# Two attentions and a mixture of experts on eight cores: key-side masks by GpSimd's select, the row of maxima by one product and a DMA, six single PSUM banks, a new order

## The diff under test

- Key-side masks: in place of the mask product, GpSimd's affine_select writes zeros into the corner of the exponentials of the diagonal tiles (128 x 2 x 128, two per key tile), and the products with the values wait for it.
- Row: one product of the eight columns of maxima with the diagonal gives 8 x 128; ScalarE copies it to SBUF and starts a DMA that lays it into the 97th row. The stacks are laid out by halves, so that the row of a pair and a half is contiguous.
- The ones in the keys' 97th row are written by ScalarE at the start, not by GpSimd after the first splits.
- PSUM: six single banks handed round; small steps (projections, values, statistics, rows) take one, tops, mixes and up-products take two neighbours.
- The values' weights are split before the second projection, and ORDER is another list: 40 products that nobody reads in place of 23.

```diff
-    "q5 w10 q6 t3 q2 t2 q1 t2 q3 t1 q1 t4 q2 t1 q1 t1 q1 t1 r1 t4 w4 r1 m1 w6 q1 m1 t1 m1 t3 m2 t2 m1 t1 m2 t1 m1 "
-    "t1 m1 r1 t1 m1 t3 m1 t1 m1 t2 m1 t2 m2 r1 n1 m1 t1 m2 t1 l1 m3 t1 m1 t5 m1 t1 m3 t1 r1 w2 t1 m1 t1 m2 t1 m1 "
...
-    "w1 l1 p3 x1 l1 x3 l1 x2 p3 x1 p1 l1 x3 l1 x6 l2 x39 "
+    "q5 w6 w4 q4 w2 q6 t2 q1 t1 q1 t3 q1 t2 q1 t2 q2 t3 q1 w2 q1 t2 w4 r1 t2 w3 t2 w1 r1 m1 t2 w6 t1 m1 t2 m3 t2 "
+    "m2 t2 m1 t1 m2 t1 m2 t1 r1 t3 m3 t1 m1 t1 r1 t3 n1 m1 t1 m1 t1 m1 t3 l1 m2 t2 m2 t2 m6 t1 m1 t1 m1 t3 m1 t1 "
+    "r1 t2 l1 r1 n1 m1 t1 m2 t2 l1 m2 t1 l1 m1 t1 m2 t2 l2 t1 m1 l1 t2 m1 r1 t1 m1 l1 t1 m1 t1 m1 t2 m1 t1 l1 m2 "
...
+    "l1 p1 x2 l1 x3 l1 x2 p1 x1 p1 l1 x2 l1 p1 x3 w4 l2 x39 "
...
-        out = [("stats",), ("weights", 0), ("gn",), ("split", 0), ("split", 1)] + self.qk(0, 0, 0)
-        out += self.qk(0, 0, 1) + [("weights", 1)] + v(0, 0, 1, 2, 3) + self.qk(0, 1, 0) + [("weights", 2)] + self.qk(0, 1, 1)
+        out = [("stats",), ("weights", 0), ("gn",), ("split", 0), ("split", 1)] + self.qk(0, 0, 0)[:1]
+        out += [("weights", 1)] + self.qk(0, 0, 0)[1:] + self.qk(0, 0, 1) + v(0, 0, 1, 2, 3) + self.qk(0, 1, 0) + [("weights", 2)] + self.qk(0, 1, 1)
...
+def crossed(s):
+
+    return s[1] == 1 and s[4] // 4 == s[3]
+
+
+N_CONSTS = 18
+SLOTS = 6
+
+SINGLE = ("gn", "qk", "v", "out", "lna", "lnm", "lnb", "lnr", "logits", "turn", "row")
...
-    return s[0] in SINGLE or s[0] in ("top", "row", "mix", "mixb")
+    return s[0] in SINGLE or s[0] in ("top", "mix", "mixb", "up")
...
-    uses = [0]
+    at = [0]
 
     def use(key):
-        add(f"slot{uses[0] % SLOTS}", key)
-        uses[0] += 1
+        n = 1 if key[0] in SINGLE else 2
+        if at[0] + n > SLOTS:
+            at[0] = 0
+        add(f"slot{at[0]}", key)
+        at[0] = (at[0] + n) % SLOTS
...
-        stacks = sb("stacks", [P, 2, CT, G, T], F32R)
-        q_st, k_st = stacks[:, 0, :, :, :], stacks[:, 1, :, :, :]
+        stacks = sb("stacks", [P, 2, CT, NH, G, HALF], F32R)
+        q_st, k_st = stacks[:, 0, :, :, :, :], stacks[:, 1, :, :, :, :]
...
-            pool.wait_ge(acts_lo, 2)
-            for g in range(CT):
-                if g > 0:
-                    pool.wait_ge(fills, g)
-                pool.memset(f(k_st[MID:MID + 1, g, :, :]), 1.0).then_inc(fills, 1)
-            pool.wait_ge(fills, CT)
             pool.memset(pad_sel[:], -1.0).then_inc(fills, 1)
-            pool.wait_ge(fills, CT + 1)
+            pool.wait_ge(fills, 1)
...
+                if s[0] in ("mix", "mixb") and crossed(s):
+                    kind, st, g, hf, k = s
+                    a = first(st, hf, k)
+                    e = 0 if kind == "mix" else 2
+                    read(s)
+                    corner = tile_of(s)[:, e:e + 2, a:a + P]
+                    pool.affine_select(out=corner, in_=corner, compare_op=ALU.is_ge, fill=0.0, base=0,
+                                       pattern=[[0, 2], [1, P]], channel_multiplier=-1).then_inc(clipped, 1)
...
-                read(s)
-                read(("mixb",) + s[1:])
+                if crossed(s):
+                    pe.wait_ge(clipped, no["clip"][("mixb",) + s[1:]])
+                else:
+                    read(s)
+                    read(("mixb",) + s[1:])
...
-                    acc = bank(s)
-                    for e in range(2):
-                        for i in range(PH):
-                            mm = pe.matmul(acc[MID:MID + 1, HALF * e + P * i:HALF * e + P * i + P],
-                                           tops[:, 0, 2 * pr + e, PH * hf + i:PH * hf + i + 1], minus_bf[:],
-                                           start=True, stop=True)
-                    filled(mm, s)
+                    filled(pe.matmul(bank(s)[0:2 * PH, 0:P],
+                                     tops[:, 0, hf, 2 * pr:2 * pr + 2, :].rearrange("p e i -> p (e i)"),
+                                     minus_bf[:], start=True, stop=True), s)
...
-                        pe.wait_ge(fills, g + 1)
-                        pe.wait_ge(row_ready, no["row"][("row", st, g, 0 if kind == "mix" else 1, hf)])
+                        pe.wait_ge(ones_in, g + 1)
+                        pe.wait_ge(row_in[g][0 if kind == "mix" else 1][hf], 16 * (st + 1))
                     a = first(st, hf, k)
-                    diag = st == 1 and k >= PH * hf
                     acc = bank(s)
                     for e in range(2):
                         j = e if kind == "mix" else 2 + e
                         at = acc[:, HALF * e:HALF * e + HALF]
-                        mm = pe.matmul(at[:, a:HALF], k_st[0:MID + 1, g, j, P * k:P * k + P],
-                                       q_st[0:MID + 1, g, j, HALF * hf + a:HALF * hf + HALF],
-                                       start=True, stop=not diag)
-                        if diag:
-                            mm = pe.matmul(at[:, a:a + P], ident_r[:], mask_kq_r[:], start=False, stop=True)
+                        mm = pe.matmul(at[:, a:HALF], k_st[0:MID + 1, g, k // PH, j, P * (k % PH):P * (k % PH) + P],
+                                       q_st[0:MID + 1, g, hf, j, a:HALF],
+                                       start=True, stop=True)
...
+            act.wait_ge(consts, 7)
+            for g in range(CT):
+                act.copy(k_st[MID:MID + 1, g, :, :, :].rearrange("p h j t -> p (h j) t"),
+                         ones32[MID:MID + 1, 0:1].unsqueeze(2).broadcast_to([1, NH * G, HALF])).then_inc(ones_in, 1)
...
-                    _, st, g, pr, hf = s
                     b, n = slot_of(s)
-                    acc = full(s).rearrange("p (e t) -> p e t", e=2)
-                    done(act.copy(q_st[MID:MID + 1, g, 2 * pr:2 * pr + 2, half(hf)], acc[MID:MID + 1, :, :]), s)
+                    acc = full(s)
+                    at = no["row"][s]
+                    if at > 2:
+
+                        _, st, g, pr, hf = next(t for t in no["row"] if no["row"][t] == at - 2)
+                        act.wait_ge(row_in[g][pr][hf], 16 * (st + 1))
+                    done(act.copy(row_sb[:, at % 2, :], acc[0:2 * PH, 0:P]), s)
 
                     act.wait_ge(slot_read[b], n)
                     act.sem_inc(row_ready, 1)
+                    _, st, g, pr, hf = s
+                    act.dma_start(f(q_st[MID:MID + 1, g, hf, 2 * pr:2 * pr + 2, :].rearrange("o e t -> o (e t)")),
+                                  f(row_sb[:, at % 2, :])).then_inc(row_in[g][pr][hf], 16)
```

More of the change, by code:

```diff
@@ L153, in added_up @@
     return s[4] in ADDED.get((s[1], s[3]), ())
-N_CONSTS = 20
-SLOTS = 3
-SINGLE = ("gn", "qk", "v", "out", "lna", "lnm", "lnb", "lnr", "logits", "turn", "up")
+def crossed(s):
[3 more added lines that the diff above has]
+SINGLE = ("gn", "qk", "v", "out", "lna", "lnm", "lnb", "lnr", "logits", "turn", "row")
 def slotted(s):
-    return s[0] in SINGLE or s[0] in ("top", "row", "mix", "mixb")
+    return s[0] in SINGLE or s[0] in ("top", "mix", "mixb", "up")
 def events(steps):
@@ L187, in events @@
             add("add", s)
+        if kind in ("mix", "mixb") and crossed(s):
+            add("clip", s)
         if kind in ("norm", "down"):
@@ L217, in bass_hybrid_kernel @@
     STACK = 16 * 3
-    assert NH == 2 and ET % RING == 0 and ET % GATES == 0 and 4 * C == T
+    assert NH == 2 and ET % RING == 0 and ET % GATES == 0 and 4 * C == T and ET == CT * NH * G
     steps = Steps(TT, NH, CT, ET).all()
@@ L226, in slot_of @@
         return slots[u]
+    last, earlier = {}, {}
+    for u in (s for s in steps if slotted(s)):
+        b = slots[u][0]
+        banks = (b,) if u[0] in SINGLE else (b, b + 1)
+        earlier[u] = list(dict.fromkeys(slots[last[n]] for n in banks if n in last))
+        for n in banks:
+            last[n] = u
     def stacks_so_far(s, g, hf):
@@ L287, in bass_hybrid_kernel @@
         mask_qk_r = sb("mask_qk_r", [P, P], F32R)
-        mask_kq_r = sb("mask_kq_r", [P, P], F32R)
         mean_w = sb("mean_w", [P, HD])
@@ L308, in bass_hybrid_kernel @@
         psums = sb("psums", [P, G, HALF])
-        tops = sb("tops", [P, NH, G, TT], BF16)
+        tops = sb("tops", [P, NH, NH, G, PH], BF16)
         rsum = sb("rsum", [P, HALF])
@@ L321, in bass_hybrid_kernel @@
         w_turn = sb("w_turn", [P, NH, HALF], F32R)
-        ident, mask_qk, mask_kq = (xn[:, 0, P * n:P * n + P] for n in range(3))
+        row_sb = w_turn[0:2 * PH, NH - 1, 0:2 * P].rearrange("p (n t) -> p n t", t=P)
+        ident, mask_qk = (xn[:, 0, P * n:P * n + P] for n in range(2))
         xt = squares
@@ L333, in bass_hybrid_kernel @@
         expert_sb = x_in[:, :, :].rearrange("p k t -> p (k t)").rearrange("p (r c) -> p r c", c=2 * C)
-        ps_slots = ctx.enter_context(nc.psum_tensor("ps_slots", [P, SLOTS, T], F32))
+        ps_slots = ctx.enter_context(nc.psum_tensor("ps_slots", [P, SLOTS * HALF], F32))
         ps_acc = ctx.enter_context(nc.psum_tensor("ps_acc", [P, 2, HALF], F32))
@@ L341, in bass_hybrid_kernel @@
         fills = sem("fills")
+        ones_in = sem("ones_in")
```

(40 more changed lines are left out.)

## The computation

```python
x = conv_attention(x)          # group norm; q, k, v by 1x1; 8 heads of 32 channels over T = 1024; projection; residual
t = to_tokens(x)               # T x 256
t = t + attention(ln(t))       # as above, causal:
#   scores = where(tril, q @ k.T / sqrt(32), -inf); W = softmax(scores); (W @ v) @ W_O + b_O
t = t + ffn(ln(t))             # 32 experts of 64, the two with the highest sigmoid score, weighted by it:
#   h = relu(t @ keys[e]); out = sum_e w[t, e] * h[e] @ values[e]
x = from_tokens(t)
```

## The kernel as it stood

| | before |
|---|---|
| median of 3 runs | 436.29 us (435.26 to 436.6) |
| profiled execution, time | 436.13 us |
| profiled execution, span of the slowest core | 434.3 us (cores 432.4 to 434.3) |
| granted clock of TensorE, mean by core | 0.984 to 0.992 |
| VectorE, ScalarE, GpSimd busy | 235.2, 222.3, 142.0 us |

### One profiled run, no edit

How to read it: one execution, slowest core, us unless ns; L and a number is a source line. 1 busy time by engine, 2 the same in 40 slices (tenths; PEclk the granted TensorE clock), 3 DMA queues, 4 the chain that set the end, 5 groups by cost and what they waited for, 6 DMA issues and landing times.

```text
span 434.3 us, 6370 instructions; the slowest of 8 cores (432.4 to 434.3 us)
## 1 busy us (share of the span) xinstructions
PE 396.2 (91%) x2417; PEld 257.1 (59%) x2417; DVE 235.2 (54%) x330; ACT 222.3 (51%) x330; POOL 142.0 (33%) x103
## 2 busy tenths in 40 slices
PE   0859899999998999999899899999999999899996
PEld 0647554443443635557667565665567778678885
DVE  3846975847678674353572977663515335332221
ACT  1613345575566267677237137347865663544541
POOL 4260405605705340750000000001543855634442
PEclk9969899999999899999999999999999999999999
DMA  7284660000000000602405062000310120010001
GB/s 170 124 190 100 150 143 1 0 2 1 2 0 2 0 2 0 148 1 48 100 0 131 17 146 97 2 1 10 114 48 2 55 68 0 2 48 2 1 0 48
DMA packets 12029, 21.42 MB, mean 49 GB/s; under 512 B 2400, under 2 KB 2400, under 8 KB 11872
## 3 DMA queue, kind: packets, MB, share of 16 engines
q1 hardware_dynamic: 12000, 21.02, 19.1%
HBM read 7.38 MB, written 1.05 MB: 19 GB/s over the span
## 4 chain that ended last, share of the span: by engine, by line
PE 74%; DVE 14%; issue 4%; ACT 4%; DMA 2%; SPq 1%; ACTq 0%; DVEq 0%
PE ps_slots L832 12%; PE ps_acc L673 10%; DVE tops L1219 8%; PE ps_slots L799 8%; PE ps_slots L618 7%; PE ps_slots L619 6%; PE ps_acc L687 6%; PE ps_slots L620 6%; PE ps_acc L618 3%; PE ps_acc L620 3%; PE ps_acc L619 3%; PE ps_slots L899 2%; DMA sel_w<-sel_dram 2%; PE ps_slots L715 1%; PE ps_slots L816 1%
## 5 line engine op out<-in xcount | busy, mean ns | idle before, releaser
L1219 DVE TENSOR_REDUCE tops<-ps_slots 128x2 bf16<-128x1024 f32 (+2 forms) x112 | 120.6, 1112 | 46.2 <-PE ps_slots L799 32.1
L1014 ACT ACTIVATE probs<-ps_slots 128x1024 f32<-128x1024 f32 (+3 forms) x70 | 63.1, 920 | 35.7 <-PE ps_slots L832 25.4
L799 PE MATMUL ps_slots<-stacks 96*128 96x512 f32 (+2 forms) x224 | 71.3, 411 | 10.9 <-issue 5.5
L832 PE MATMUL ps_slots<-stacks 97*128 97x512 f32 (+3 forms) x224 | 71.5, 403 | 2.9 <-DVE tops L1219 1.5
L609 POOL TENSOR_TENSOR psums<-psums,probs 128x1024 f32<-128x1024 f32 x18 | 42.4, 2380 | 63.1 <-PE ps_acc L673 37.3
L799 PEld LDWEIGHTS ps_slots<-stacks 96*128 96x128 f32 x224 | 38.1, 196 | 39.7 <-issue 15.2
L596 POOL TENSOR_TENSOR w_lo<-nat,w_hi 128x512 fp32r<-128x512 f32 x32 | 41.3, 1290 | 54.8 <-ACT w_hi L1100 54.8
L832 PEld LDWEIGHTS ps_slots<-stacks 97*128 97x128 f32 x224 | 39.0, 189 | 30.8 <-issue 15.1
L590 POOL TENSOR_TENSOR stacks<-x_in,stacks 128x512 fp32r<-128x512 f32 x16 | 20.2, 1290 | 112.1 <-ACT stacks L1078 112.1
L1331 DVE SCALAR_TENSOR_TENSOR nat<-ps_slots,nat 128x512 f32<-128x512 f32 x32 | 22.1, 691 | 55.5 <-PE ps_slots L620 43.8
L1100 ACT CAST w_hi<-nat 128x512 fp32r<-128x512 f32 x32 | 19.9, 621 | 45.6 <-DVE nat L1331 45.6
(11 more groups left out here) (156 smaller groups left out, 633.5 us busy)
## 6 DMA issues: line engine op xcount, KB each, us to landing
stacks<-nat SPq DMA_DIRECT2D x96, 128.0 KB, 2.4
x_in<-experts_dram SPq DMA_DIRECT2D x16, 256.0 KB, 2.9
x_in<-x_in_dram SPq DMA_DIRECT2D x4, 256.0 KB, 3.9
probs<-mats_dram SPq DMA_DIRECT2D x2, 512.0 KB, 8.4
probs<-mats_dram SPq DMA_DIRECT2D x1, 1024.0 KB, 9.8
out_dram<-res_norm SPq DMA_DIRECT2D x4, 256.0 KB, 2.1
sel_w<-sel_dram SPq DMA_DIRECT2D x1, 32.0 KB, 7.9
gnw<-norm_dram SPq DMA_DIRECT2D x1, 2.0 KB, 7.4
```

The lines of the kernel that those rows point to most:

```text
L799: mm = pe.matmul(acc[:, HALF * e:HALF * e + n_keys], q_st[0:MID, g, j, P * i:P * i + P], k_st[0:MID, g, j, HALF * kh:HALF * kh + n_keys], ...
L832: mm = pe.matmul(at[:, a:HALF], k_st[0:MID + 1, g, j, P * k:P * k + P], q_st[0:MID + 1, g, j, HALF * hf + a:HALF * hf + HALF], start=True, ...
L1014: done(act.activation(tile_of(s)[:, e:e + 2, a:HALF], acc[:, :, a:HALF], ACT.Exp, scale=SCALE), s)
L1219: done(dve.reduce_max(tops[:, kh, 2 * pr:2 * pr + 2, i], acc[:, :, 0:cols(st, i, kh)], AX_X), s)
```

## Expected

The prediction took TensorE to bound the stretch and to lose about 16 us net; with 8 us returned as waits and 1 us for banks and earlier value weights, 436.3 - 16 + 8 - 1 = 427 us, range 417 to 437 us.

## Timing with the edit

Change in run time: -3.2%.

The kernel after takes 422.14 us (median of 3 runs, 422.09 to 422.27) against 436.29 us: ratio 0.9682, 95% interval 0.9656 to 0.9707, 14.2 us less.

What follows compares the result with a forecast made beforehand.

Steps and rivals of the forecast that it cites:

- TensorE bounds it: Stretch the change touches: TensorE busy 396.2 us of a 434.3 us span, 74% of the last-ending chain its own work.
- The masks were worth 14.7 us: Causal attention: taking the 64 key-side mask products off TensorE removes 14.7 us.
- The rows were worth 10.1 us less 1.5 to 3.5: Rows of maxima on TensorE: 128 products, 10.1 us, shrink to 16, an estimated 1.5 to 3.5 us.
- Half of the gain was to go back to waits for selects, rows and maxima, 8 us: TensorE's waits for selects, rows and VectorE's maxima: half of the 16 us net gain taken back, 8 us.
- the forecast's fear: Masked tiles, rows and maxima: TensorE's removed work turns into waits for selects, row transfers and VectorE's maxima.
- The forecast's unfavourable case of 442 us: Selects stall TensorE 0.5 us at 32 tiles, transfers 0.75 us at 16 rows: 28 us against 22 removed; slower 0.13.
- The earlier value weights and single banks were worth 1 us: Single PSUM banks and the earlier split of the value weights: together counted as 1 us gained.
- The 17 extra products that nobody reads were charged 6 us: TensorE: 17 added warming products cost about 6 us, by 8.0 us for 23, partly laid into existing waits.

## Looking back

### Why the forecast had the direction right and three terms of its sum wrong

The kernel became 14.2 us faster (436.29 to 422.14 us, ratio 0.968, interval 0.966 to 0.971). The main cause is two things of about the same size. One is the new order together with the ones that ScalarE writes at the start in place of GpSimd: alone on the kernel before, these two (with the value weights' split moved up) took 429.7 us against 437.2 us measured beside it, ratio 0.982 (0.979 to 0.985). The other is the row of maxima by one product and a DMA: with the eight products and the ScalarE copy put back, the kernel after took 430.0 us, 7.9 us more. The masks, which the forecast priced highest, are worth 1.0 us at the metric, less than the runs can tell: with them put back the kernel took 423.2 us, ratio to before 0.971 (0.965 to 0.977). The median of the eight cores, which one late core hardly moves, shows them better: 413.9 to 417.0 us in the three runs after, 418.3 to 419.2 us with the masks put back, 422.9 to 424.8 us with the rows put back, and 432.9 us before.

**TensorE bounds it: right.** TensorE's share of the chain that ended last was 74% before and is 76% after, VectorE's fell from 14% to 10%.

**The masks were worth 14.7 us: wrong, and the largest step that failed.** The price was the busy time of the group. A mask product's record is 0.22 us long, but the next product started 0.06 us after the mask's start, so the records overlap the neighbours' records. From start to next start, with waits left out, the 64 masks took 6.6 us before. Cores that kept their clock lost about 5 us when the masks were put back (412.4 to 414.0 us became 417.5 to 421.4 us). Why only 1.0 us of it reached the metric is the clock's part, below. The Trainium skill, "TensorE: Matmul & The Clock Gate", section "Single matmul latency", gives (398 + N) / 2.4 ns for a single bf16 matmul of N columns at full clock, which for 128 columns is 219 ns. Its section "Back-to-back issue gap" gives N / 2.4 + 2.5 ns from one to the next, 56 ns for 128 columns, and about 81 ns in a real kernel's stream of weight loads and matmuls. This trace agrees with the first two figures: 0.22 us on record (the profile models a matmul's end, its start is measured) and mostly 0.06 us to the next start; the mean of the 64 is 6.6 / 64 = 0.10 us.

**The rows were worth 10.1 us less 1.5 to 3.5: right.** That is 6.6 to 8.6 us, and undoing them, with the copy and the bank pair, cost 7.9 us. Here the group's busy time did nearly measure the chain, since the rows come as eight short products in a row: at 2.4 GHz such a bunch is on record for 0.61 us in all, and the next product starts 0.54 us after its beginning. From start to next start, with waits left out, the 128 products took 8.8 us before and the 16 take 2.1 us after, 6.7 us less.

**Half of the gain was to go back to waits for selects, rows and maxima, 8 us: wrong, these waits did not come.** On the slowest core the idle time fell, from 434.3 - 396.2 = 38.1 us to 420.5 - 390.2 = 30.3 us; 4.6 us of this is a wait ahead of the first tops, told below. TensorE's waits for the maxima of the tops' slots are 4.0 us before and 4.0 us after. No wait of a mix for the row's DMA is on its list, and the one wait for a select is 0.2 us (the first line from before, the others from after):

```profile
PE ps_slots L799 <- DVE tops L1219: 4.0, 11, 0.5
```

```profile
PE ps_slots L822 <- DVE tops L1245: 4.0, 12, 0.5
...
PE ps_acc L696 <- POOL probs L611: 0.2, 1, 0.2
```

But that holds in the new order only. With the old order and all the rest of the change the kernel took 444.2 us, against 436.9 us for the kernel before measured beside it: the same wait for maxima was 8.4 us, idle time 45.8 us, and the clock 0.950 of full. So of the forecast's fear the part on maxima describes what the change without its order does, and the new order is what avoids it. The forecast's unfavourable case of 442 us lies near that time by luck: it rests on 16 us of stalls for selects and 12 us for the row's transfers, and in that run TensorE waited 1.1 us for selects and 0.3 us for the row's DMA. That the freed time turns into idle time, and idle time into a lower clock, fits these numbers; no run holds the clock and changes the waits alone.

**The earlier value weights and single banks were worth 1 us: mis-sized, because the new list and the ones were left out.** Before, TensorE stood still for 4.92 us ahead of the first tops, while queries and keys were being stacked, and ran what followed at half clock:

```profile
27.04 2.90 PE L799 MATMUL ps_slots<-stacks 96*128 96x512 f32 x6 [4.92 <-issue]
```

```profile
26.00:32.50 6.50, 5.46 (x19) 4.72 (x20) 3.49 (x3) 0.00 (x0) 3.20 (x3) 0.50 0.89 206
```

After, 36 products of 256 columns for the values fill that wait, and the first tops wait 0.33 us:

```profile
26.54 0.28 PE L641 MATMUL ps_slots<-w_hi,act_lo 128*128 128x256 f32 x1
27.15 1.16 PE L822 MATMUL ps_slots<-stacks 96*128 96x512 f32 x4 [0.33 <-issue]
```

Those products need the lower part of the value weights from GpSimd by then. With the new order but the ones still on GpSimd, the 7.08 us of memset stood ahead of it, the values' products waited 6.81 us, the first tops came at 36 us, and the kernel took 436.8 us, no faster than before. So the order was worth nothing without the ones moved, and the two together 7 us. The ones moved alone on the kernel before were not run; but in the kernel after with the old order, where ScalarE writes the ones too, TensorE again stood still for 5.0 us ahead of the first tops.

**The clock was no term of the sum, and it decides which core ends last.** Five cores of the profiled execution end at 412.4 to 414.0 us. Three end at 417.8 to 420.5 us, and each of them ran some 14 to 20 us between the second projections and the causal attention at 1.2 GHz. In its stretch of 13.5 us at 1.2 GHz, the slowest core finished 61 products, another core at 2.4 GHz 88 in 14 us. Ahead of it TensorE waited 0.39, 0.15 and 0.34 us for VectorE's maxima. With the masks put back no core of the profiled execution has such a stretch, and the cores end within 4 us of each other: the masks' time came off, but at the metric most of it was lost again on the slowest core. That taking the masks off brings the stretch is not shown. With the new order and the ones on the kernel before, masks still on TensorE, one core of eight ran 20 us at 1.2 GHz there and ended at 431.0 us, the others at 423.0 to 425.3 us. What makes a core fall in one execution and not in another stays open.

**The 17 extra products that nobody reads were charged 6 us: about right as a cost, but they paid it back.** From start to next start, with waits left out, the 40 take 12.2 us and the 23 before took 7.5, so 4.7 us. Without 30 of the 40 the kernel took 424.6 us (422.0 to 430.8), no faster, at a mean clock of 0.963 to 0.980 where it was 0.970 to 0.996; all eight cores then ran some 13.5 us of the first attention at 1.2 GHz, and none did with the 40. So the cost came back as clock, as near as these runs can tell.

So the errors had opposite signs: masks too dear by 8 us and more, and against them 8 us of waits that did not come and a term of 1 us that was 7. That the total came within 4.9 us is luck: these errors cancelled.

### What to carry to other kernels

Price a matmul that is to be taken out by the time from its start to the next start, in the timeline; the busy time of its group counts overlapping records, here 14.7 us against 6.6. When a change brings a new order, look for what the order needs early (here the lower weights from an engine that was busy with 7 us of ones), and undo the order and the mechanisms each on its own: everything but the order made this kernel 7 us slower, and the order alone did nothing. On eight cores read the view of the cores before the page: the clock of the slowest one took back up to 8 us that the others had gained.

### What the runs showed of the hardware that was not expected

Starting a DMA from ScalarE's queue took ScalarE 632 ns for each of the 16 rows (median of the issues), so with its 252 ns copy a row still takes 0.88 us of ScalarE's time against 1.006 us before. In four of the 16, ScalarE's next instruction had been released before the issue was over, and it started 0.68 to 0.76 us after the issue's start. The shorter copy saves ScalarE little; TensorE's share of the gain is the 6.7 us above.

```profile
L1023 ACTq DMA_DIRECT2D stacks<-w_turn x16: 632/632/1224, 49.6 to 283.1; - x16
```

Waits of well under half a microsecond each, 0.39, 0.15 and 0.34 us within 2 us, stood directly ahead of a fall of the granted clock to 1.2 GHz that lasted some 14 us. On one core of the kernel before with the new order and the ones moved, 20 us ran at 1.2 GHz although TensorE's records covered all 20.00 us of them.
